# Graph attention on eight cores: adj added onto bytes by transfers, and x's node sum made by adding transfers

**Trace summary.** The page is one execution under the profiler, slowest core; times in us unless marked ns, Lnnn a source line. Parts: engine busy times, 40 slices in busy tenths (PEclk is TensorE's granted clock), DMA queues, the critical chain, the costliest instruction groups (busy, mean ns, idle before and its releaser), DMA issues.

```text
span 99.8 us, 2725 instructions; the slowest of 8 cores (98.2 to 99.8 us)
## 1 busy us (share of the span) xinstructions
PE 85.1 (85%) x1129; PEld 81.2 (81%) x1129; DVE 86.8 (87%) x175; ACT 74.7 (75%) x130; POOL 1.8 (2%) x13
## 2 busy tenths in 40 slices
PE   0089999698899999999999998999999999999100
PEld 0058999547799999999999997999999999999000
DVE  0032999799999999999999999999999999998971
ACT  5001387958999999999999999999999999600110
POOL 6000000000000000000000000000000000000000
PEclk9999999999999999999999999999999999999995
DMA  2999999998809785840000000000000000000003
GB/s 13 288 233 287 299 312 355 328 361 177 351 3 312 154 338 95 309 170 1 7 0 0 0 7 0 0 7 0 0 0 7 0 3 7 0 0 7 0 0 105
DMA packets 2460, 11.32 MB, mean 113 GB/s; under 512 B 272, under 2 KB 656, under 8 KB 1424
## 3 DMA queue, kind: packets, MB, share of 16 engines
q1 hardware_dynamic: 2160, 10.88, 35.1%
q10 hardware_dynamic: 288, 0.26, 0.8%
HBM read 10.88 MB, written 0.26 MB: 112 GB/s over the span
## 4 chain that ended last, share of the span: by engine, by line
PE 76%; DVE 13%; DMA 4%; issue 2%; ACT 1%; DVEq 0%
PE acc L680 64%; PE acc L654 9%; DMA wts<-weights 4%; DVE own_parts L424 3%; PE acc L632 2%; DVE own_parts L419 1%; DVE own_below L381 1%; DVE joined L474 1%; DVE y L606 1%; DVE y L582 1%; ACT features L297 1%; DVE edges L352 1%; DVE kmat L368 1%; PE small L642 1%; DVE joined L562 1%
## 5 line engine op out<-in xcount | busy, mean ns | idle before, releaser
L277 ACT ACTIVATE xT<-srows,features 128x512 fp8e4<-128x512 f32 x64 | 43.0, 1000 | 1.5 <-PE srows L632 1.5
L680 PE MATMUL acc<-own_parts,kmat 128*128 128x198 bf16 (+1 forms) x384 | 35.9, 244 | 0.0
L680 PEld LDWEIGHTS acc<-own_parts,kmat 128*128 128x128 fp8e4 x384 | 31.6, 96 | 0.0
L277 ACT ACTIVATE own_below<-srows,features 128x512 fp8e4<-128x512 f32 x32 | 23.1, 1167 | 0.0
L680 PE MATMUL acc<-own_parts,edges 128*128 128x99 bf16 x320 | 17.9, 207 | 0.8 <-DVE own_parts L424 0.8
L680 PEld LDWEIGHTS acc<-own_parts,edges 128*128 128x128 fp8e4 x320 | 16.4, 96 | 1.2 <-DVE own_parts L424 1.2
L424 DVE TENSOR_TENSOR own_parts<-own_parts 128x528 f32<-128x528 f32 (+1 forms) x20 | 16.3, 815 | 0.3
L680 PE MATMUL acc<-adj_rows,kmat 128*128 128x198 bf16 x128 | 12.8, 251 | 0.0
L297 ACT COPY features<-acc 128x396 f32<-128x396 f32 (+1 forms) x11 | 5.0, 482 | 9.6 <-PE acc L654 9.6
L680 PEld LDWEIGHTS acc<-adj_rows,kmat 128*128 128x128 fp8e4 x128 | 11.2, 97 | 0.0
L368 DVE SCALAR_TENSOR_TENSOR kmat<-xT,edges 128x512 uint32<-128x512 uint32 (+2 forms) x18 | 11.2, 623 | 0.0
(11 more groups left out here) (72 smaller groups left out, 56.2 us busy)
## 6 DMA issues: line engine op xcount, KB each, us to landing
adj_rows<-adj_t SPq DMA_DIRECT2D x8, 1024.0 KB, 9.0
xT<-x_t SPq DMA_DIRECT2D x3, 512.0 KB, 8.3
xT<-x_t SPq DMA_DIRECT2D x2, 256.0 KB, 4.4
y<-x_own SPq DMA_DIRECT2D x1, 256.0 KB, 8.4
wts<-weights ACTq DMA_DIRECT2D x1, 129.0 KB, 3.9
out<-y ACTq DMA_DIRECT2D x1, 128.0 KB, 1.7
out<-y SPq DMA_DIRECT2D x1, 128.0 KB, 1.7
```

Source lines behind the costliest of these rows:

```text
L277: nc.scalar.activation(below[g % CSLOTS][:, i * ROWS:(i + 1) * ROWS].bitcast(fp8), srow[h] if h else s_negative[:, :], ACT.Sign, bias=t[:, ...
L680: return nc.tensor.matmul(sums(h, j)[:, of], masks[:, cols].bitcast(fp8), parts16[h % VSLOTS][:, b * GT + i, 1::2][:, of], start=b == 0 an ...
```

**Old kernel.**

- time, median of 3: 101.52 us (101.09 to 101.84)
- the profiled execution's own time: 101.58 us
- its span on the slowest core: 99.8 us (cores 98.2 to 99.8)
- TensorE busy: 85.1 us, 85%
- VectorE busy: 86.8 us, 87%
- ScalarE busy: 74.7 us, 75%
- GpSimd busy: 1.8 us, 2%
- transfers: 11.32 MB, all loads of adj and x from SyncE's queue

**Reference program.**

```python
ht = (h @ W).reshape(n, 4, 32).transpose(1, 0, 2)        # h is x, 4096 x 128 float32
src = einsum('hnd,hd->hn', ht, a[:, :32, 0])
tgt = einsum('hnd,hd->hn', ht, a[:, 32:, 0])
e = src[:, :, None] + tgt[:, None, :]
e = where(e >= 0, e, 0.01 * e)
e = where(adj_mat[None] > 0, e, -9e15)                   # adj is int32, 4096 x 4096, 0 or 1
attn = softmax(e, axis=-1)
h_prime = einsum('hnm,hmd->hnd', attn, ht)
out = layernorm(x + h_prime)
```

**Change tried.** adj is no longer loaded as int32 rows. GpSimd fills every byte of `edges` with 0x7F, and then issues eight transfers that add the int32 block (0 or 1) onto these bytes: 0x7F without an edge, 0x80 with one. VectorE's conversion becomes a shift right by 1 and an AND with 0x40 in each byte, on packed 32-bit words, in place. `below` is now an int8 (-1, 0 or 1) whose sign bits are kept, and `kmat` is (edges OR 0x80) AND below. The sign of the masks is turned, so the later subtraction is turned too. The third set of split features gets a buffer of its own, since the slots of adj are gone.

x is loaded as before for the projections. For its sum, GpSimd loads it once more after adj: columns 0 to 1024 plainly, and the other three blocks of 1024 columns are added onto these one after another, each waiting for those before. ScalarE then sums 1024 columns instead of 4096, behind the comparisons of group 12, and TensorE's product with the weights moves from group 3 to group 11.

```diff
-    EDGE, BELOW_SHIFT = -0.125, 2
+    NO_EDGE, EDGE_SHIFT, EDGE_BITS, MINUS_BITS = 0x7F7F7F7F, 1, 0x40404040, 0x80808080
+    ADJ_AFTER = 2
...
-    ES_AT, MEAN_AT, MEAN_READ_AT = 6, 3, 9
-    SUMS = ((0, 1024), (1024, 4096))
-    SUM_AFTER = 3
+    ADDED = X_CUTS[2]
+    ES_AT, SUM_AT, MEAN_AT, MEAN_READ_AT = 6, 12, 11, 17
...
-            for k in range(G):
-                if k >= ASLOTS:
-
-                    sp.wait_ge(adj_converted, k - ASLOTS + 1)
-                sp.dma_start(adj_rows[:, k % ASLOTS, :],
-                             adj_t[k]).then_inc(adj_in[k % ASLOTS], 16)
...
+            for k in range(G):
+                pool.memset(edges[:, k, :].bitcast(u32), NO_EDGE).then_inc(no_edges, 1)
+            pool.wait_ge(x_in[ADJ_AFTER], 16)
+            for k in range(G):
+                pool.wait_ge(no_edges, k + 1)
+                pool.dma_start(edges[:, k, :], adj_t[k], accum_op=ALU.add).then_inc(adj_in[k], 16)
+
+            for i in range(XCH):
+                some = x_t[F * X_CUTS[i]:F * X_CUTS[i + 1]].rearrange("(p c) -> p c", p=F)
+                if X_CUTS[i] < ADDED:
+                    pool.dma_start(x_acc[:, X_CUTS[i]:X_CUTS[i + 1]], some).then_inc(x_added, 16)
+                else:
+                    pool.wait_ge(x_added, 16 * i)
+                    pool.dma_start(x_acc[:, :], some, accum_op=ALU.add).then_inc(x_added, 16)
...
-                    act.wait_ge(x_summed, len(SUMS))
...
-                if p == SUM_AFTER:
-                    sum_nodes(0)
-            act.wait_ge(proj_read, FILLS)
-            sum_nodes(1)
...
+                if g == SUM_AT:
+
+                    act.wait_ge(x_added, 16 * XCH)
+                    nc.scalar.activation(unread[:, :], x_acc[:, :], ACT.Copy,
+                                         accum_out=x_sum[:, :]).then_inc(x_summed, 1)
...
-                dve.wait_ge(adj_in[k % ASLOTS], 16 * (k // ASLOTS + 1))
-                nc.vector.tensor_scalar(edges[:, k, :].bitcast(fp8), adj_rows[:, k % ASLOTS, :], 0.0, EDGE,
-                                        ALU.is_gt, ALU.mult, saturate=False).then_inc(adj_converted, 1)
+                dve.wait_ge(adj_in[k], 16)
+                nc.vector.tensor_scalar(edges[:, k, :].bitcast(u32), edges[:, k, :].bitcast(u32), EDGE_SHIFT, EDGE_BITS,
+                                        ALU.logical_shift_right, ALU.bitwise_and).then_inc(adj_converted, 1)
...
-                                               below[g % CSLOTS][:, cols].bitcast(u32), BELOW_SHIFT,
-                                               edges[:, GROUPS[g][1], cols].bitcast(u32), ALU.logical_shift_right,
+                                               edges[:, GROUPS[g][1], cols].bitcast(u32), MINUS_BITS,
+                                               below[g % CSLOTS][:, cols].bitcast(u32), ALU.bitwise_or,
                                                ALU.bitwise_and).then_inc(k_ready, 1)
```

More of the change, by code:

```diff
@@ L31, in graph_attention_residual_norm @@
     u8 = mybir.dt.uint8
+    i8 = mybir.dt.int8
     ALU = mybir.AluOpType
@@ L58, in graph_attention_residual_norm @@
     JB = NT // HEAD_BANKS
-    CSLOTS, KSLOTS, ASLOTS, JSLOTS, VSLOTS = 16, 4, 4, 2, 3
+    CSLOTS, KSLOTS, JSLOTS, VSLOTS = 16, 4, 2, 3
     OWN_CSLOTS = 8
@@ L123, in graph_attention_residual_norm @@
         y = sb("y", [P, NT, F], fp32)
-        adj_rows = sb("adj_rows", [P, ASLOTS, GC], i32)
         edges = sb("edges", [P, G, GC], u8)
@@ L129, in graph_attention_residual_norm @@
         features = sb("features", [P, T, H, S], fp32)
-        own_parts = sb("own_parts", [P, VSLOTS - 1, T, 2 * KP], fp32)
+        own_parts = sb("own_parts", [P, VSLOTS, T, 2 * KP], fp32)
         amask = sb("amask", [P, 2, H], fp32)
@@ L140, in graph_attention_residual_norm @@
         s_negative = sb("s_negative", [P, ROWS], fp32)
-        unread = sb("unread", [P, N], bf16)
-        x_sums = sb("x_sums", [P, len(SUMS)], fp32)
+        x_acc = sb("x_acc", [P, ADDED], fp32)
+        unread = sb("unread", [P, ADDED], bf16)
+        x_sum = sb("x_sum", [P, 1], fp32)
         tcol = sb("tcol", [H, 1], fp32)
@@ L165, in graph_attention_residual_norm @@
         below = [own_below[:, i, :] if i < OWN_CSLOTS else late_below[:, i - OWN_CSLOTS, :] for i in below_slot]
-        late_parts = adj_rows[:, :, :].rearrange("p s c -> p (s c)").bitcast(fp32)[:, 0:T * 2 * KP]
-        parts = [own_parts[:, v, :, :].rearrange("p t c -> p (t c)") for v in range(VSLOTS - 1)] + [late_parts]
+        parts = [own_parts[:, v, :, :].rearrange("p t c -> p (t c)") for v in range(VSLOTS)]
         parts16 = [v.bitcast(bf16).rearrange("p (t c) -> p t c", t=T) for v in parts]
@@ L190, in graph_attention_residual_norm @@
         w_in, y_in = sem("w_in"), sem("y_in")
-        adj_in = [sem(f"adj_in{i}") for i in range(ASLOTS)]
+        adj_in = [sem(f"adj_in{i}") for i in range(G)]
+        no_edges = sem("no_edges")
         y_out = sem("y_out")
@@ L201, in graph_attention_residual_norm @@
         s_filled = sem("s_filled")
+        x_added = sem("x_added")
         x_summed, mean_filled, mean_read = sem("x_summed"), sem("mean_filled"), sem("mean_read")
@@ L273, in compare @@
                     act.wait_ge(s_filled, 1)
-                    act.wait_ge(x_summed, len(SUMS))
                 if g >= CSLOTS and i == 0:
                     act.wait_ge(k_ready, g - CSLOTS + 1)
-                nc.scalar.activation(below[g % CSLOTS][:, i * ROWS:(i + 1) * ROWS].bitcast(fp8),
+                nc.scalar.activation(below[g % CSLOTS][:, i * ROWS:(i + 1) * ROWS].bitcast(i8),
                                      srow[h] if h else s_negative[:, :], ACT.Sign, bias=t[:, b * GT + i, h:h + 1],
@@ L283, in _ @@
             first_late = next(k for k in own_tiles if below_slot[k // GT] >= OWN_CSLOTS)
[L285 to L292, removed]
             for p in range(FILLS):
@@ L380, in compare @@
                 dve.wait_ge(scores_copied, 1)
-                nc.vector.tensor_scalar(below[g][:, i * ROWS:(i + 1) * ROWS].bitcast(fp8),
+                nc.vector.tensor_scalar(below[g][:, i * ROWS:(i + 1) * ROWS].bitcast(i8),
                                         s_negative[:, :], t[:, tile, 0:1], 1.0, ALU.is_le, ALU.subtract,
@@ L415, in split_step @@
                         dve.wait_ge(group_summed, last_of[h - VSLOTS] + 1)
-                    elif h == VSLOTS - 1:
-                        dve.wait_ge(adj_converted, ASLOTS + (end * 2 * KP - 1) // GC + 1)
                     ins = nc.vector.tensor_tensor(sides[:, :, :, 0, :],
@@ L488, in combine @@
                     after_step()
-                    step(nc.vector.tensor_tensor(heads[:, some], joined[:, some, :, 1, :], joined[:, some, :, 0, :],
+                    step(nc.vector.tensor_tensor(heads[:, some], joined[:, some, :, 0, :], joined[:, some, :, 1, :],
                                                  ALU.subtract))
@@ L567, in subtract @@
                 after(i)
-                link_bank(i, nc.vector.tensor_tensor(last_head[:, rows[i]], joined[:, H - 1, rows[i], 1, :],
-                                                     joined[:, H - 1, rows[i], 0, :], ALU.subtract))
+                link_bank(i, nc.vector.tensor_tensor(last_head[:, rows[i]], joined[:, H - 1, rows[i], 0, :],
+                                                     joined[:, H - 1, rows[i], 1, :], ALU.subtract))
             def add_mean(i):
@@ L721, in _ @@
                 if g == MEAN_AT:
-                    pe.wait_ge(x_summed, len(SUMS))
+                    pe.wait_ge(x_summed, 1)
                     pe.wait_ge(s_own_ready, 1)
[L726 to L729, removed]
+                    nc.tensor.matmul(mean_place, x_sum[:, :].broadcast_to([P, P]), wts[:, 0:F],
+                                     start=True, stop=True).then_inc(mean_filled, 1)
                 if g < ALLG - 2:
```

**Predicted.** The prediction took TensorE's masked products, from 26.66 to 91.17 us, as the bound, with VectorE's chain before them. 101.5 less 0.5 ahead of the products and 0.45 for the gap gave 100.6 us, range 99.6 to 103.5.

**After the run.** The edit cost 21.6% of the run time.

The kernel after takes 123.02 us (median of 4 runs, 122.45 to 123.52), the kernel before 101.34 us in the same comparison: ratio 1.2155, 95% interval 1.2112 to 1.2197. It is 21.7 us slower. In some executions of the kernels here two or more cores have a granted clock near 0.82 and a span some 8 us longer than the others; such cores are left out of every comparison.

A forecast was written before the change was run, and what follows sets the result against it.

The forecast's parts named there:

- the second load of x complete at 41 us: Transfers: adj and second x, 10.5 MB from 8 us at 320 GB/s, done about when ScalarE reaches its new sum.
- The way to slower: Adding transfers, shown by no row, might run slow and delay x for ScalarE; chance 0.24 of slower by over 1%.
- If adding runs a quarter slower: Second x comes at 52 us, ScalarE's comparisons end 11 us late, and the time is about 108 us.
- The slack: Of the 11 us by which ScalarE's comparisons would end late if adding were slower, some 3 us are slack.
- A conversion of 0.5 us, and a lead for VectorE: VectorE's adj conversions: 0.5 us each, about 0.7 less than before; seven of them give about 5 us of lead.
- TensorE's pause of 0.47 us at 60 us: Gap in TensorE's masked products behind two late VectorE reductions; with VectorE's lead it goes, gaining 0.45 us.
- 0.5 us was to be gained ahead of the masked products: VectorE's chain before 26.66 us: first conversion about 0.7 us shorter, splitting released some 0.2 us later by the exponentials.
- The conversions need adj by 53 us: VectorE's conversions: even if adding transfers run slower, they themselves need adj only by 53 us.

**Why the prediction was wrong.**

The kernel became 21.7 us slower, where 0.9 us faster was forecast, because ScalarE stands still for 26.2 us in front of its new sum of x. It asks for it at 39.3 us, behind the comparisons of group 12, and the second load of x is complete only at 65.5 us. The masks of all later groups hang on its comparisons, and it has 44 us of them left. They end 25.9 us later than before (110.8 us against 84.9, each on the slowest core): 26.2 of wait and 1.15 of sum, less 1.3 of an earlier start and 0.1 of shorter pauses. Of this 3.9 us are absorbed behind its last comparison, and 22.0 us of span are left. That the wait is the cause is shown from both sides. With x's part of the change taken out, and adj's left in, the kernel takes 101.17 us (0.9972 of the time before). With every transfer left in and only the request for the sum moved from group 12 to group 23, the cores that kept their clock come back from 118-122 us of span to 99.2-101.5.

**The forecast had the second load of x complete at 41 us, as ScalarE asks for it: the step that failed.** It counted adj and the second x as 10.5 MB from 8 us at 320 GB/s. It holds no term for the three additions waiting for each other, and that is the larger miss. The three blocks that are added took 18.6 us instead of the 5 us that their 1.6 MB take at 320 GB/s. Loaded plainly and without waits, behind the same adj, they were complete at 50.1 us and the kernel took 108.16 us. With the waits kept and plain writes in the place of adding it took 117.40 us. So of the 14.9 us that the chain costs, 5.6 are the adding (6.1 us a link instead of 3.9 on the slowest cores) and 9.2 are that each link begins only when the last has reported. Each of these is a difference against a single execution. The 6.8 us that 108.16 us still is above the kernel before are the place of the second x behind adj, without any chain.

The stretch ahead of the chain, adj and x's first 1024 columns, was mis-sized too: it lasted until 46.9 us instead of 36. The windows of core 4 divide these 11 us, as an estimate. The transfer engines were not free at 8 us: the first load of x and the core's own rows filled them until 12 us (254 GB/s written from 10 to 12 us), which is 4 us. adj took from 12 to 42 us where 320 GB/s gives 26.2 us: 3.8 more. x's first columns took 4.9 us to their landing where 320 GB/s gives 1.6: 3.3 more. With adj only narrowed to bytes and not added (and the rest of the change as it is) the time fell by 4.7 us, to 118.33.

The Trainium skill, "DMA: Bandwidth & Descriptors", section "Anatomy of one DMA — SWDGE (gpsimd) path", gives about 2.0 us fixed plus bytes at 436 GB/s for a transfer of GpSimd; for 0.52 MB that is an estimate of 3.2 us. The plain link agrees, with 3.0 to 3.8 us from the end of its issue to the next issue or to ScalarE's sum; the adding one, with 4.2 to 5.7 us, does not. The same page, "Rules for kernel authors", says that an accumulating transfer must wait for an earlier one onto the same bytes, since one of the two additions may be lost; no run here takes that wait away from additions. By that rule the waits of this chain cannot be left out while all blocks are added onto one place.

**The way to slower was named, and mis-sized.** "If adding runs a quarter slower" gave x at 52 us and 108 us of time. That it comes late, stops ScalarE and moves the end is what happened; x came 13 us later than that, because the chain's term was missing there too. The slack, put at some 3 us, was 3.9. A chance of 0.24 for slower was too low for a plan whose two events were computed to fall on the same microsecond.

**A conversion of 0.5 us, and a lead for VectorE.** Right: it takes 0.42 us instead of 1.20, and VectorE runs ahead; with x's part taken out it waits 3.6 us for TensorE near 55 us, where it had been full.

**TensorE's pause of 0.47 us at 60 us, ahead of head 2, was to go.** Right: with x's part taken out TensorE goes from one group to the next there without a gap.

**0.5 us was to be gained ahead of the masked products.** Right on some cores only. With x's part taken out, the two cores that kept their clock have spans of 97.5 and 97.7 us. Over eight executions of each kernel the median span of the cores with a mean clock of 0.98 or more is 97.6 us, against 98.9 before: 1.3 us gained, where 0.95 was forecast. In the profiled execution the granted clock of the six other cores fell to 0.50-0.64 between 20 and 22.5 us, after TensorE had stood idle for 0.57 to 1.03 us ahead of the transpose of the maxima and for 0.62 us ahead of the small product behind it, and the score rows took 4.2 to 4.5 us instead of 2.84. Before, this befell two of eight cores and cost nothing that shows: on the other six TensorE waited twice some 0.4 us for VectorE's splitting, on these two not at all. With the faster conversion one such wait of 0.36 us is left to hide it. Median spans where the clock was lower are 98.6 us with either kernel, and since the slowest core sets the time, 0.3 us are left. Why it is more frequent was not isolated. On the two cores that kept their clock the idle piece ahead of the transpose is 0.53 and 0.55 us, and before it was 0.2 to 0.6 on all eight; VectorE's comparisons ahead of it took 488 to 500 ns on average instead of 477 to 481. Core 0, the slowest there, also lost about 1 us earlier, behind a slow copy (below).

**The conversions need adj by 53 us.** adj was in time: VectorE waits 0.2 us for it in the whole kernel after.

**What to carry to other kernels.**

Transfers that add onto the same place form a chain; cost it by its links (issue, movement, landing, about 6 us each for 0.5 MB here), not by its bytes over the bandwidth, and add the queue that it stands behind, from the moment at which the transfer engines are free. When the computed arrival and the request fall together, the work that makes the request must be able to slip: ask later than the arrival, and earlier than the reader, as the move of the request by eleven groups shows, and keep a full engine, as ScalarE is here, from waiting for what nobody needs yet. A faster pass on a full engine is worth only the gaps of the engine that sets the pace: of some 6 us that VectorE saved, 1.3 us on the cores that kept their clock and 0.3 us of the time.

**What the runs showed of the hardware.**

- A chained addition of 0.5 MB takes 5.1 to 6.5 us in the kernel after, with the queues otherwise empty, and 10 to 12.5 us beside plain loads that fill the transfer engines; a plain one in the same chain 3.5 to 4.3 us. GpSimd is occupied 0.87 us by issuing an adding transfer of this size, and 0.53 us by a plain one.
- Adding int32 onto bytes runs at about 296 GB/s of the source, against some 330 (83 GB/s written) when it is only narrowed and 320 of plain loads, so it is the chain and not the adding alone that is dear.
- The granted clock fell to 0.50, 1.2 GHz, in the 50 to 70 us stretch in which TensorE stood idle, and its mean over 70 to 80 us was 0.90; ScalarE was the limit then, so this cost nothing that shows. With ScalarE's wait gone, and the same transfers, it stayed at 1.00.
- A copy of VectorE of 128x128 that takes 0.22 us in the kernel before took 2.57 us on core 0 with x's part taken out, from 4.04 us, beside GpSimd's eight fills of edges (2.79 to 6.54 us), and 0.24 to 0.97 us on the other cores, beside the same fills. The Trainium skill, "SBUF — State Buffer", section "Who interferes with whom", says that VectorE's two-port modes and GpSimd exclude each other for whole instructions; the trace of core 0 agrees, where the copy ended at 6.61 us, just behind the last fill, and the first score row came about 1.5 us later for it. On core 5 the same copy took 0.24 us, so not every copy beside fills is held.
